# A graph kernel's third stage: the attention mask is added by GpSimd instead of TensorE, and VectorE takes its operations in another order

## The chip, the cores and the metric

The kernel runs on one core of a Trainium2 chip. The metric is the device time of one execution in microseconds; the time of a kernel is the median of its runs. A trace is one profiled execution. Its engines are TensorE (PE for the products, PEld for the weight loads), VectorE (DVE), ScalarE (ACT), GpSimd (POOL) and SyncE (SP).

## The reference

Four graph layers, each with a layer norm and a relu ahead of it and a residual sum behind it, run over x of shape (64, 128, 256): 64 graphs of 128 nodes with 256 features, and one adjacency matrix for all. The change lies in the third layer, a graph attention of four heads and then of one:

```python
Wh = jnp.einsum('bnf,hfo->bhno', x, W)
f1 = jnp.einsum('bhno,ho->bhn', Wh, a[:, :O])
f2 = jnp.einsum('bhno,ho->bhn', Wh, a[:, O:])
e = f1[:, :, :, None] + f2[:, :, None, :]
e = jnp.where(e > 0, e, LEAKY_ALPHA * e)
e = jnp.where(adj[None, None] > 0, e, NEG_INF)
attn = jax.nn.softmax(e, axis=-1)
return jnp.einsum('bhnm,bhmo->bhno', attn, Wh)
```

The four heads' results go through an elu into a second attention of one head (`W_out`), then an elu, a two-layer network with a residual, and a layer norm. The fourth layer is one more attention of one head.

## The kernel before, in words

x stays in SBUF. The work goes in groups of two graphs (G = 2), 32 groups, in three loops of steps: the first layer, the second, and the third and fourth together (`step2`, from about 547 us on). In the third loop each engine has its own list of operations for a step. A step works on six groups at once: group t begins (flag `f`: features, scores, exponentials, projection), group t-1 is at the heads' attention (`m`), t-2 at the output product (`o2`), t-3 at the last attention (`l`), t-4 at the small network (`e`), t-5 in the fourth layer (`s`). So steps 5 to 31 have all of it, the first steps less. The order of work on an engine is the order in which it is written; engines meet at semaphores.

What the change touches, in a step, for the group that begins:

- VectorE makes `left` and `right` out of the features f1 and f2 (the last of them at L884) and releases `lr_step`. TensorE's `scores` waits for it. For each of the two graphs it first multiplies a unit matrix with `hide2` (L1601), a tile with -3e38 where there is no edge and 0 elsewhere, for all four heads, and then adds `left` times `right` (L1604) in the same PSUM bank. Both products of one kind come first, then both of the other.
- ScalarE's `scores_out(c)` (L1175) copies a bank through a leaky relu into the SBUF tile `probs[:, c]` (128 x 4 x 128) and releases `scores2`.
- VectorE's `soft(c)` (L798) waits for `scores2` and takes the four heads' maxima; ScalarE's `exp_scores(c)` (L1181) takes the exponentials.

VectorE's order around it: `elu_head(1)`, `soft(0)`, the moments of y (L917), `soft(1)`, statistics of the next group's x (L280), `low_head(0)` (L793), their moments (L295), `low_head(1)`, then the fourth layer's residual `last_features` (L834), the norm's products (L933) and its sum into x (L941), which needs GpSimd's `bias_pool`, and further on `last_moments` (L828), `elu_head(2)` (L788), `normalise(1)` and `elu_head(3)`. `low_head(i)` subtracts from a head's tile its rounded copy that ScalarE's `high_head(i)` (L1169) made, so that TensorE can multiply in two parts; both of its inputs are in SBUF.

GpSimd in a step: it adds eps to y's variance (L536), takes its power (L538), adds a row to x (`bias_pool`, L354, 128 x 512), then four small operations for the next group's norm (L309 to L315), and four for the fourth layer's.

ScalarE, after `scores_out`: `high_head(0)`, the fourth layer's copy, the last attention's copy p3T (L1239), `high_head(1)`, `exp_scores(0)`, an exponential of the last attention (L1250), `exp_scores(1)`, the fourth layer's exponentials, `project_out(0)` and `(1)`, `exp_head(2)` (L1162), the next group's norm (L325), `exp_head(3)`, `high_head(2)`, and the copy p4T (L1142) that TensorE's `last_attend` (L1667) reads.

TensorE, after `scores`: two output products (L1560), the last attention's transposes (L1617), `project(0)` (L1532), `attend_last` (L1624), two heads, an output product, `project(1)`, `last_attend` (L1667), `first_ffn` (L1633).

Of the kernel before, what the change touches and what calls it, by code (L numbers as in the profile page):

```python
# [17 lines left out]
ALU = mybir.AluOpType  # L18
# [6 lines left out]
G = 2  # L25
# [26 lines left out]
def run_steps(eng, groups, step, turn=2, deepest=3, begun=-2):  # L52


    for t in range(begun, groups + deepest):
        step(Step(t, t % turn, groups))


def positive(n):

    return not isinstance(n, int) or n > 0


def build_program(nc, x, adj, L0_gnn_Wq, L0_gnn_bq, L0_gnn_Wk, L0_gnn_bk, L0_gnn_Wv, L0_gnn_bv, L0_gnn_Wo,
# [10 lines left out]
    with ctx:  # L75
        def sb(name, shape, dt=FP32):
            return ctx.enter_context(nc.sbuf_tensor(name, shape, dt))

        def sem(name):
            return ctx.enter_context(nc.semaphore(name))  # L80
# [18 lines left out]
        ident_bf = sb("ident_bf", [N, N], BF16)  # L99
# [5 lines left out]
        hide2 = sb("hide2", [N, 4, N], BF16)  # L105
# [29 lines left out]
        probs = sb("probs", [N, 4, 4, N])  # L135
# [82 lines left out]
        bank = [ctx.enter_context(nc.psum_tensor(f"bank{i}", [N, 512], FP32)) for i in range(8)]  # L218
# [42 lines left out]
        def pre_group(k, at, lag):  # L261


            there, g, p = at.group(lag)
            if there:
                return not early(k, g), k, g, p
            return k < 2 and isinstance(g, int) and NG <= g < NG + 2, k + 1, g - NG if isinstance(g, int) else g, p
# [21 lines left out]
        def moments_dve(k, at):  # L289
            there, k, g, p = pre_group(k, at, -2)  # L290
            if not there:
                return
            s = pre[k]
            for c in range(G):
                last = nc.vector.bn_aggr(mv[:, p, c, :], st[:, p, c, :])  # L295
            last.then_inc(s.stats, 1)
# [52 lines left out]
        def bias_pool(pool, k, at, row):  # L349
            there, g, p = at.group(0)  # L350
            if not there:
                return
            pool.wait_ge(pre[k].h, g + 1)
            nc.gpsimd.tensor_tensor(x_group(g), x_group(g), row[:, :, :].broadcast_to([N, G, D]), ALU.add).then_inc(pre[k].bias, 1)  # L354
# [40 lines left out]
        s2_full = sem("s2_full")  # L395
        scores2 = sem("scores2")
        soft2 = sem("soft2")
        soft2n = sem("soft2n")
        exp2 = sem("exp2")
        pT2_full = sem("pT2_full")  # L400
# [80 lines left out]
        @block.sync  # L481
        def _(sp):
            sp.dma_start(consts[:, 0:N + 5], shape_consts[:, 0:N + 5]).then_inc(ident_loaded, 16)
            sp.dma_start(x_group(0), x_d[:, 0:G, :]).then_inc(x_loaded[0], 16)
            for i, w in enumerate((L0_gnn_Wq, L0_gnn_Wk, L0_gnn_Wv, L0_gnn_Wo)):
                sp.dma_start(raw[:, i], w.rearrange("(c p) d -> p c d", p=N)).then_inc(w_loaded[i], 16)
            sp.dma_start(x_group(1), x_d[:, G:2 * G, :]).then_inc(x_loaded[1], 16)
            sp.dma_start(bo_row[:, 0, :], L0_gnn_bo.partition_broadcast(N)).then_inc(rows_loaded, 16)
            for p in range(2):
                sp.wait_ge(x_loaded[p], 16)  # L490
                sp.dma_start(x_group(2 + p), x_d[:, (2 + p) * G:(3 + p) * G, :]).then_inc(x_loaded[p], 16)
            for dst, src in LATER_LOADS:
                sp.dma_start(dst, src).then_inc(later_loads_done, 16)
            for i in range(2, NG // 2):
                for p in range(2):
                    sp.wait_ge(x_loaded[p], i * 16)
                    sp.dma_start(x_group(i * 2 + p), x_d[:, (i * 2 + p) * G:(i * 2 + p + 1) * G, :]).then_inc(x_loaded[p], 16)
            for g in range(NG):
                sp.wait_ge(pre[PHASES - 1].x, g + 1)
                sp.dma_start(out_d[:, g * G:(g + 1) * G, :], x_group(g)).then_inc(out_stored, 16)  # L500
            sp.wait_ge(out_stored, NG * 16)


        @block.gpsimd
        def _(pool):
            nc.gpsimd.memset(pow_half[:, :], -0.5)
            nc.gpsimd.memset(eps_tile[:, :], LN_EPS)
            nc.gpsimd.memset(minus_one[:, :], -1.0)
            nc.gpsimd.memset(ones[:, :], 1.0)
            nc.gpsimd.memset(wf_hi[:, :, :].bitcast(FP32), 0.0)  # L510
            nc.gpsimd.memset(wf_lo[:, :, :].bitcast(FP32), 0.0)
            nc.gpsimd.memset(ones_r[:, :].bitcast(FP32), 1.0)
            nc.gpsimd.memset(wh_f[:, :, :], 0.0).then_inc(pool_setup, 1)
            pool.wait_ge(pool_setup, 1)

            def step0(at):
                if isinstance(at.t, int) and at.t == 0:
                    pool.wait_ge(dve_setup, BO_DONE)
                bias_pool(pool, 0, at, bo_row)
                pre_pool(pool, 0, at)  # L520

            run_steps(pool, NG, step0)
            if PHASES > 1:
                pool.wait_ge(late_setup, LATE_DONE)

                def step1(at):
                    bias_pool(pool, 1, at, degb_row)
                    pre_pool(pool, 1, at)

                run_steps(pool, NG, step1, begun=0)  # L530
            if PHASES > 2:
                def step2(at):
                    there, g, p = at.group(4)
                    if there:
                        pool.wait_ge(y_step, g * 3 + 3)
                        nc.gpsimd.tensor_tensor(var_y[:, :], mv_y[:, :, 1], eps_tile[:, :], ALU.add).then_inc(y_norm, 1)  # L536
                        pool.wait_ge(y_norm, g * 2 + 1)
                        nc.gpsimd.tensor_tensor(rstd_y[:, :], var_y[:, :], pow_half[:, :], ALU.pow).then_inc(y_norm, 1)  # L538
                    bias_pool(pool, 2, at, beta_row)
                    pre_pool(pool, 2, at)  # L540
                    last_pre_pool(pool, at)

                run_steps(pool, NG, step2, deepest=4, begun=0)
# [4 lines left out]
        def _(dve):  # L548
# [229 lines left out]
            def step2(at):  # L778
                f, g, p = at.group(0)
# [4 lines left out]
                s, gs, _ = at.group(5)  # L784
# [6 lines left out]
                def low_head(i, gm):  # L791
                    dve.wait_ge(hd2_hi, gm * 4 + i + 1)
                    nc.vector.tensor_tensor(headsT_lo[:, i].rearrange("p k c n -> p k (c n)"), em[:, i % 2],  # L793
                                            headsT_hi[:, i].rearrange("p k c n -> p k (c n)").bitcast(FP32), ALU.subtract).then_inc(hd2_lo, 1)

                def soft(c):
                    dve.wait_ge(scores2, g * 2 + c + 1)
                    nc.vector.tensor_reduce(negtop2[:, c, :], probs[:, c], AX.X, ALU.max, negate=True).then_inc(soft2, 1)  # L798

                def normalise(c):  # L800
# [30 lines left out]
                def last_features():  # L831
                    dve.wait_ge(h3_ready, gs + 1)
                    xs = x_all[:, gs * G:(gs + 1) * G, F3:D]
                    nc.vector.tensor_tensor(xs, xs, h3[:, :, 0:F3], ALU.add)  # L834
# [75 lines left out]
                    elu_head(1)  # L910
                if e:
                    dve.wait_ge(y_step, ge * 3 + 2)
                if f:
                    soft(0)
                if e:
                    for c in range(G):
                        last = nc.vector.bn_aggr(mv_y[:, c, :], st_y[:, c, :])  # L917
                    last.then_inc(y_step, 1)
                if f:
                    soft(1)  # L920
                pre_dve(dve, 2, at)
                stats_written(dve, 2, at)
                if m:
                    low_head(0, gm)
                moments_dve(2, at)
                if m:
                    low_head(1, gm)
                if s:
                    last_features()
                if e:  # L930
# [52 lines left out]


            run_steps(dve, NG, step2, deepest=5, begun=0)


# [305 lines left out]
        def _(pe):  # L1293
# [204 lines left out]
            def step2(at):  # L1498
                f, g, p = at.group(0)
# [4 lines left out]
                s, gs, _ = at.group(5)  # L1504
# [91 lines left out]
                def scores():  # L1596
                    pe.wait_ge(lr_step, g * 4 + 4)
                    if positive(g):
                        pe.wait_ge(whs_ready, g * 4)
                    for c in range(G):  # L1600
                        nc.tensor.matmul(bank[1 + c][:, :], ident_bf[:, :], hide2[:, :, :], start=True, stop=False)  # L1601
                    for c in range(G):
                        rows = slice(c * 32, (c + 1) * 32)
                        nc.tensor.matmul(bank[1 + c][:, :], left[rows, :], right[rows].rearrange("p h n -> p (h n)"),  # L1604
                                         start=False, stop=True).then_inc(s2_full, 1)

                def scores_last():
                    pe.wait_ge(wh2_dve, gl * 2 + 2)
# [101 lines left out]
                if f:  # L1710
                    scores()
# [80 lines left out]
```

## Time and profile before

| | |
|---|---|
| time, median of three runs | 1422.06 us (1419.46 to 1422.16) |
| profiled execution | 1423.5 us, span from first to last instruction 1421.7 us |
| TensorE busy (products; weight loads) | 1371.7 us (96%); 1225.1 us (86%) |
| VectorE, ScalarE, GpSimd busy | 1136.5 us (80%), 1012.5 us (71%), 355.7 us (25%) |
| mean granted clock of TensorE | 0.995 |
| chain that ended last | TensorE 77%, ScalarE 14%, VectorE 3%, GpSimd 1% |

A busy TensorE is not a TensorE at its peak, since products overlap and their ends are modelled. The chain that ended last is followed back from the last instruction: at each point to what released it, or to the operation before it on the same engine. Spans on GpSimd are rough.

### The profile page before, as it was taken

What the parts mean: (1) busy time and instruction counts of PE and PEld (TensorE: products, weight loads), DVE (VectorE), ACT (ScalarE), POOL (GpSimd) and SP (SyncE); (2) the same over time, 40 slices, a digit from 0 to 9 for tenths busy, and PEclk for the clock granted to TensorE, in tenths of its full rate; (3) what the DMA queues carried; (4) which work ended last, traced back from release to release, by engine and by line L of the source; (5) the groups of instructions that cost most, each with busy time, mean ns of one, the idle gap of its engine ahead of it and who ended that gap; (6) DMA issues with size and microseconds to landing.
All of it is one profiled execution on the core that took longest, in us unless ns stands there. A gap on an engine that the chain in (4) does not pass through costs nothing.

```text
span 1421.7 us, 32325 instructions
## 1 busy us (share of the span) xinstructions
PE 1371.7 (96%) x11584; PEld 1225.1 (86%) x11653; DVE 1136.5 (80%) x2732; ACT 1012.5 (71%) x3245; POOL 355.7 (25%) x684
## 2 busy tenths in 40 slices
PE   8999999999989998999999999999999999999996
PEld 7888888888869996889889888988898889888984
DVE  5788888776769886678888888888888888888775
ACT  4778888888865555767777777777777777777643
POOL 2122222211226662212121221221212212212111
PEclk9999999999999999999999999999999999999999
DMA  7600000000000000000000000000000000000000
GB/s 252 173 8 2 2 2 2 2 2 2 2 1 2 1 1 1 1 2 9 9 9 16 9 9 16 9 16 9 8 16 9 9 16 9 16 9 9 16 16 23
DMA packets 23999, 25.67 MB, mean 18 GB/s; under 512 B 1952, under 2 KB 23200, under 8 KB 23712
## 3 DMA queue, kind: packets, MB, share of 16 engines
q1 hardware_dynamic: 23120, 23.54, 5.2%
q8 instruction: 93, 1.52, 0.4%
q14 instruction: 66, 0.54, 0.1%
q10 hardware_dynamic: 720, 0.07, 0.0%
HBM read 15.21 MB, written 8.39 MB: 17 GB/s over the span
## 4 chain that ended last, share of the span: by engine, by line
PE 77%; ACT 14%; issue 4%; DVE 3%; POOL 1%; ACTq 0%; POOLq 0%; DVEq 0%
PE bank L1560 10%; PE bank L1532 7%; PE bank L1463 6%; PE bank L1346 6%; PE bank L1545 4%; PE bank L1369 4%; PE bank L1447 4%; PE bank L1316 4%; PE bank L1633 3%; PE bank L1592 3%; PE bank L1354 3%; PE bank L1434 2%; PE bank L1425 2%; ACT probs L1181 2%; PE bank L1650 2%
## 5 line engine op out<-in xcount | busy, mean ns | idle before, releaser
L1013 ACT ACTIVATE probs<-bank,negtop 128x128 f32<-128x128 f32 x512 | 185.6, 413 | 48.5 <-DVE negtop L718 48.5
L1560 PE MATMUL bank<-wout_hi,headsT_hi 128*128 128x258 f32 x512 | 153.3, 299 | 0.0
L1560 PE MATMUL bank<-wout_lo,headsT_hi 128*128 128x258 f32 x512 | 144.7, 283 | 0.0
L1560 PE MATMUL bank<-wout_hi,headsT_lo 128*128 128x258 f32 x512 | 144.6, 282 | 0.0
L1545 PE MATMUL bank<-probsT,whs 128*128 128x128 f32 x1024 | 136.2, 276 | 0.2 <-ACT probsT L1189 0.2
L309 POOL TENSOR_TENSOR var_eps<-mv,eps_tile 128x2 f32<-128x2 f32 x96 | 35.0, 365 | 404.8 <-DVE mv L295 404.8
L1013 ACT ACTIVATION_READ_ACCUMULATOR probs<-bank,negtop 128x1 f32 x512 | 129.2, 252 | 0.0
L1545 PEld LDWEIGHTS bank<-probsT,whs 128*128 128x128 f32 x1024 | 124.3, 192 | 0.9 <-ACT probsT L1189 0.4
L793 DVE TENSOR_TENSOR headsT_lo<-em,headsT_hi 128x512 fp32r<-128x512 f32 x128 | 110.9, 866 | 6.7 <-ACT headsT_hi L1169 5.5
L536 POOL TENSOR_TENSOR var_y<-mv_y,eps_tile 128x2 f32<-128x2 f32 x32 | 6.8, 211 | 433.1 <-DVE mv_y L917 433.1
L1532 PE MATMUL bank<-wh_hi,hT_hi 128*128 128x512 f32 x256 | 107.2, 419 | 4.1 <-ACT whs L1155 2.0
L325 ACT ACTIVATE h<-x_all,shift,rstd 128x256 f32<-128x256 f32 x192 | 105.0, 597 | 4.3 <-POOL shift L315 4.3
L1560 PEld LDWEIGHTS bank<-wout_hi,headsT_hi 128*128 128x128 f32 x512 | 96.8, 189 | 7.4 <-issue 7.4
L1532 PE MATMUL bank<-wh_hi,hT_lo 128*128 128x512 f32 x256 | 101.6, 397 | 0.0
L1532 PE MATMUL bank<-wh_lo,hT_hi 128*128 128x512 f32 x256 | 101.5, 397 | 0.0
L1181 ACT ACTIVATE probs<-probs,negtop 128x128 f32<-128x128 f32 x256 | 99.4, 392 | 0.7 <-DVE negtop L798 0.7
L715 DVE TENSOR_REDUCE negtop<-bank 128x4 f32<-128x512 f32 x128 | 87.7, 685 | 13.0 <-PE bank L1434 13.0
L1560 PEld LDWEIGHTS bank<-wout_lo,headsT_hi 128*128 128x128 f32 x512 | 97.3, 190 | 0.0
L1560 PEld LDWEIGHTS bank<-wout_hi,headsT_lo 128*128 128x128 f32 x512 | 96.7, 189 | 0.0
L788 DVE SCALAR_TENSOR_TENSOR em<-em,bank 128x512 f32<-128x512 f32 x128 | 86.8, 680 | 11.0 <-ACT em L1162 10.8
L1169 ACT CAST headsT_hi<-em 128x512 fp32r<-128x512 f32 x128 | 80.8, 632 | 3.5 <-DVE em L788 1.7
L1369 PE MATMUL bank<-consts,probs 128*128 128x128 f32 x512 | 74.9, 279 | 6.2 <-ACT probs L1013 3.6
(247 smaller groups left out, 4551.9 us busy)
## 6 DMA issues: line engine op xcount, KB each, us to landing
x_all<-in_x SPq DMA_DIRECT2D x32, 256.0 KB, 2.9
out_x<-x_all SPq DMA_DIRECT2D x32, 256.0 KB, 2.1
wh<-in_L_gnn_W_heads SPq DMA_DIRECT2D x2, 512.0 KB, 9.6
a_heads<-in_L_gnn_a_heads SPq DMA_DIRECT2D x1, 1024.0 KB, 12.5
wout<-in_L_gnn_W_out SPq DMA_DIRECT2D x1, 1024.0 KB, 11.6
raw<-in_L_gnn_W SPq DMA_DIRECT2D x1, 512.0 KB, 4.1
ffn<-in_L_gnn_w SPq DMA_DIRECT2D x2, 256.0 KB, 7.4
probsT<-in_L_gnn_Wq SPq DMA_DIRECT2D x1, 256.0 KB, 3.6
```

The costliest lines, as they stand in the source:

```text
L325: last = nc.scalar.activation(h[:, p, c, :], x_all[:, bass.ds(g * G + c, 1), :].rearrange("p a d -> p (a d)"), ACT.Relu, bias=shift[:, p, ...
L715: nc.vector.tensor_reduce(negtop0[:, r, :], bank[4 + r][:, :].rearrange("p (k n) -> p k n", k=4), AX.X, ALU.max, negate=True).then_inc(top ...
L788: nc.vector.scalar_tensor_tensor(em[:, i % 2], em[:, i % 2], 1.0, bank[3 + i % 2][:, :].rearrange("p (k n) -> p k n", k=KC), ALU.min, ALU. ...
L793: nc.vector.tensor_tensor(headsT_lo[:, i].rearrange("p k c n -> p k (c n)"), em[:, i % 2], headsT_hi[:, i].rearrange("p k c n -> p k (c n) ...
L1013: last = nc.scalar.activation(probs[:, r, i, :], bank[4 + r][:, i * N:(i + 1) * N], ACT.Exp, bias=negtop0[:, r, i:i + 1], scale=float(DH) ...
L1181: last = nc.scalar.activation(probs[:, c, hh, :], probs[:, c, hh, :], ACT.Exp, bias=negtop2[:, c, hh:hh + 1], accum_out=sum2[:, c, hh:hh + 1])
L1346: last = nc.tensor.matmul(dst[:, o * G * N:(o + 1) * G * N], w[:, k, o * N:(o + 1) * N], src[:, k].rearrange("p c n -> p (c n)"), start=(k ...
L1369: last = nc.tensor.transpose(bank[2 + r % 2][:, k * N:(k + 1) * N], probs[:, r, k, :], ident)
L1463: last = nc.tensor.matmul(dst[:, c * D:(c + 1) * D], src[:, pb, k, c, :], w[:, first + k, :], start=(k == 0 and src is hT1_hi and w is w1T ...
L1532: last = nc.tensor.matmul(bank[1 + half][:, :], src[:, k, c, :], w[:, k, 2 * half:2 * half + 2, :].rearrange("p h o -> p (h o)"), start=(k ...
L1545: last = nc.tensor.matmul(bank[3 + i % 2][:, (o * G + c) * N:(o * G + c + 1) * N], whs[:, pm, c, i * D + o * N:i * D + (o + 1) * N], probs ...
L1560: last = nc.tensor.matmul(bank[5 + c][:, 0:D + 2], src[:, i, o, c, :], w[:, k, :], start=(k == 0 and src is headsT_hi and w is wout_hi), s ...
```

## The change

The mask product leaves `scores`, and the score product now starts the bank by itself. GpSimd gets, at the head of its step, for each of the two graphs a wait for `scores2`, then probs = probs + hide2 in place (an f32 tile plus a bf16 tile), and releases a new semaphore `masked2`, for which `soft` waits instead of `scores2`. The mask is thus added behind the leaky relu. In VectorE's step `soft(0)` moves behind `low_head(0)` and `soft(1)` behind `low_head(1)`.

```diff
@@ gpsimd, step2
                 def step2(at):
+                    scored, gf, _ = at.group(0)
+                    if scored:
+                        for c in range(G):
+                            pool.wait_ge(scores2, gf * 2 + c + 1)
+                            nc.gpsimd.tensor_tensor(probs[:, c], probs[:, c], hide2[:, :, :], ALU.add).then_inc(masked2, 1)
                     there, g, p = at.group(4)
@@ vector, step2
                 def soft(c):
-                    dve.wait_ge(scores2, g * 2 + c + 1)
+                    dve.wait_ge(masked2, g * 2 + c + 1)
@@
-                if f:
-                    soft(0)
                 if e:
                     for c in range(G):
                         last = nc.vector.bn_aggr(mv_y[:, c, :], st_y[:, c, :])
                     last.then_inc(y_step, 1)
-                if f:
-                    soft(1)
                 pre_dve(dve, 2, at)
                 stats_written(dve, 2, at)
                 if m:
                     low_head(0, gm)
+                if f:
+                    soft(0)
                 moments_dve(2, at)
                 if m:
                     low_head(1, gm)
+                if f:
+                    soft(1)
                 if s:
                     last_features()
@@ tensor, scores
                     for c in range(G):
-                        nc.tensor.matmul(bank[1 + c][:, :], ident_bf[:, :], hide2[:, :, :], start=True, stop=False)
-                    for c in range(G):
                         rows = slice(c * 32, (c + 1) * 32)
                         nc.tensor.matmul(bank[1 + c][:, :], left[rows, :], right[rows].rearrange("p h n -> p (h n)"),
-                                         start=False, stop=True).then_inc(s2_full, 1)
+                                         start=True, stop=True).then_inc(s2_full, 1)
```

## Rows read from the trace of the kernel before

**Rows 1.** Busy time of each engine by stretch, full steps of the third stage:
```profile
core 0: us, PE busy (x) PEld busy (x) DVE busy (x) ACT busy (x) POOL busy (x), PEclk, DMA share, GB/s
630.00:1340.00 710.00, 699.14 (x5265) 635.41 (x5292) 607.94 (x1479) 525.29 (x1543) 158.20 (x296) 1.00 0.03 11
```

**Rows 2.** Chain in order of time: start, us, engine and line:
```profile
1032.46 0.71 PE bank L1667 x4
...
1058.34 0.71 PE bank L1667 x4
```

**Rows 3.** Timeline, weight loads: start, us, engine, line, operation [idle before]:
```profile
1042.51 0.11 PEld L1601 LDWEIGHTS bank<-hide,ident_bf 128*128 128x128 bf16 x2 [0.21 <-DVE right L884]
1043.05 0.18 PEld L1604 LDWEIGHTS bank<-right,left 32*128 32x128 f32 x2 [0.42 <-issue]
```

**Rows 4.** Timeline of ScalarE in the same step:
```profile
1044.32 0.59 ACT L1175 ACTIVATE probs<-bank 128x512 f32<-128x512 f32 x1
...
1045.28 0.63 ACT L1169 CAST headsT_hi<-em 128x512 fp32r<-128x512 f32 x1
...
1048.07 0.63 ACT L1169 CAST headsT_hi<-em 128x512 fp32r<-128x512 f32 x1
...
1055.46 0.59 ACT L1162 ACTIVATE em<-bank 128x512 f32<-128x512 f32 x1
...
1057.40 0.63 ACT L1169 CAST headsT_hi<-em 128x512 fp32r<-128x512 f32 x1
```

**Rows 5.** Timeline of VectorE in the same step:
```profile
1045.18 0.68 DVE L798 TENSOR_REDUCE negtop<-probs 128x4 f32<-128x512 f32 x1
1045.77 0.24 DVE L917 BATCH_NORM_AGGREGATE mv_y<-st_y 128x2 f32<-128x6 f32 x2
1045.93 0.65 DVE L798 TENSOR_REDUCE negtop<-probs 128x4 f32<-128x512 f32 x1
1046.50 0.74 DVE L280 BATCH_NORM_STATS2 st<-x_all 128x6 f32<-128x256 f32 x2
1047.27 1.58 DVE L793 TENSOR_TENSOR headsT_lo<-em,headsT_hi 128x512 fp32r<-128x512 f32 x1
...
1048.93 0.65 DVE L793 TENSOR_TENSOR headsT_lo<-em,headsT_hi 128x512 fp32r<-128x512 f32 x1
1049.51 0.41 DVE L834 TENSOR_TENSOR x_all<-x_all,h 128x256 f32<-128x256 f32 x1
1049.85 0.87 DVE L933 SCALAR_TENSOR_TENSOR probsT<-probsT,mv_y,gamma_row 128x256 f32<-128x256 f32 x2
1050.75 0.88 DVE L941 SCALAR_TENSOR_TENSOR x_all<-probsT,rstd_y,x_all 128x256 f32<-128x256 f32 x2
...
1055.59 0.24 DVE L828 BATCH_NORM_AGGREGATE mv_last<-st_last 128x2 f32<-128x6 f32 x2
1056.08 0.69 DVE L788 SCALAR_TENSOR_TENSOR em<-em,bank 128x512 f32<-128x512 f32 x1 [0.25 <-ACT em L1162]
```

**Rows 6.** Timeline of GpSimd in the same step:
```profile
1046.09 0.20 POOL L536 TENSOR_TENSOR var_y<-mv_y,eps_tile 128x2 f32<-128x2 f32 x1 [14.05 <-DVE mv_y L917]
1046.37 0.69 POOL L538 TENSOR_TENSOR rstd_y<-var_y,pow_half 128x2 f32<-128x2 f32 x1
1047.02 1.28 POOL L354 TENSOR_TENSOR x_all<-x_all,beta_row 128x512 f32<-128x512 f32 x1
```

**Rows 7.** GpSimd's L354 in this stage: duration ns min/median/max, first and last start:
```profile
L354 POOL TENSOR_TENSOR x_all<-x_all,beta_row x32: 1267/1291/1642, 542.1 to 1331.6; 128x512 f32<-128x512 f32 x32
```

**Rows 8.** Timeline of VectorE and GpSimd at two places of early steps:
```profile
593.32 0.69 DVE L793 TENSOR_TENSOR headsT_lo<-em,headsT_hi 128x512 fp32r<-128x512 f32 x1 [0.32 <-ACT headsT_hi L1169]
...
593.35 1.22 POOL L311 TENSOR_TENSOR rstd<-var_eps,pow_half 128x2 f32<-128x2 f32 x1
...
598.66 0.69 DVE L804 TENSOR_TENSOR probs<-probs,rsum 128x512 f32<-128x512 f32 x1
...
598.88 1.63 POOL L354 TENSOR_TENSOR x_all<-x_all,beta_row 128x512 f32<-128x512 f32 x1 [3.76 <-ACT h L325]
```

**Rows 9.** Chain in order of time, step 0:
```profile
554.10 3.19 ACT probs L1181 x16
```

More of the change, by code:

```diff
@@ L397, in build_program @@
         soft2 = sem("soft2")
+        masked2 = sem("masked2")
         soft2n = sem("soft2n")
```

## The prediction

> **What bounds the kernel now.** I read the page first, for the busy shares and the chain that ended last (the table above): TensorE leads both. The busy times by stretch then show the third stage's full steps, where TensorE works 699 of 710 us, so it has hardly a gap [rows 1]. The chain in order of time shows what a step is: the products of `last_attend` (L1667) start at 1032.46 and again at 1058.34, so a step takes 25.88 us; they read p4T, which ScalarE copies as the last of a row of operations that the chain passes through, right behind `high_head(2)` [rows 2]. (From here on times in this step are given without the leading 10, so 58.34 is 1058.34.) A step is thus a ring: from p4T through TensorE to the head scores, on to `attend_last`, then through ScalarE (`exp_scores(1)`, `project_out`, `exp_head`, `high_head(2)`) back to p4T. VectorE and GpSimd are beside it, and what matters is how much room they have. 27 steps (5 to 31) are of this kind.
>
> **What the removed products are worth.** The first weight load of the mask product is at 42.51, right after VectorE's `right` released it, that of the score product at 43.05 [rows 3]. The score product needs the same release, so it moves up by 0.54 us, and everything behind it on TensorE with it, unless something else holds the ring. If nothing did, 27 x 0.54 = 14.6 us would be gained. `scores_out` on ScalarE does not come earlier: it starts at 44.32 behind ScalarE's own work, with no wait [rows 4].
>
> **The room on VectorE.** The next thing on the ring that VectorE must deliver is `elu_head(2)` (L788 at 56.08), which ScalarE's `high_head(2)` (L1169 at 57.40) reads [rows 4, 5]. VectorE reaches it at 55.59 + 0.16 (two aggregations, as from 45.77 to 45.93) = 55.75 and waits for ScalarE. It takes 0.69 and a handover 0.03 (ScalarE's L1162 ends at 56.05, L788 starts at 56.08), so it could be late by 57.40 - 0.72 - 55.75 = 0.93 us before the step gets longer, and by 0.39 before any of the 0.54 is lost. Call VectorE's lateness at L941 (50.75 before) L: the step changes by L - 0.93, and never by less than -0.54. No VectorE operation between L941 and L788 has a wait in the rows, so L arrives in full.
>
> **What the added work costs: where the sum is decided.** The mask adds are two tensor_tensor of 128x512 on GpSimd in each step. The nearest row is `bias_pool` (L354), same engine, shape and operation: 1.28 us [rows 6]. The mask operand is bf16, which no GpSimd row of that size has. Below I bound it by 1.28 x 6/8 = 0.96 (cost by bytes read), above by 1.64, the longest L354 [rows 7]; I take 1.28, since it is the same count of elements.
>
> These adds do not only take time on GpSimd. `low_head(0)` (L793) takes 1.58 us and `low_head(1)`, the same operation, 0.65 [rows 5]. The long one issues at 47.27, while L354 runs from 47.02 to 48.30, and ends 0.55 behind it. So a VectorE operation with two inputs in SBUF stands still until GpSimd's big operation is through. The reverse holds too: L354 issued at 598.88 under VectorE's L804 (598.66 to 599.35) takes 1.63 and ends 1.16 behind it; the power operation L311 issued at 593.35, 0.03 behind L793, takes 1.22 and ends 0.56 behind it [rows 8]. An operation with one such input does not stand still: the statistics L280 take 0.74 for two, the second under L354, and `soft` reads one tile. The Trainium skill states this as a rule (SBUF — State Buffer, Who interferes with whom): one read and write port pair is shared, a VectorE operation with two SBUF inputs and a GpSimd operation that reads SBUF exclude each other, and whichever issues first keeps it for the whole instruction. These rows agree (0.65 against 1.58). It speaks against this change, which puts two more such operations into the stretch where VectorE has its own; without that exclusion the sum would be the -14.6 us above, with it the one below.
>
> Now the new order, step by step. `scores_out(0)` ends 44.92; GpSimd starts 0.08 after a release (L917 ends 46.01, L536 starts 46.09): mask 0 from 45.00 to 46.28. VectorE: aggregations from 45.18, statistics (0.77) from 45.34, `low_head(0)` issues at 46.11, with its input from ScalarE ready at 45.91. It stands still until mask 0 is through and ends at 46.83. It was waiting before the second mask issued (46.24), so I let it go first; mask 1 then ends at 46.83 + 1.16 = 47.99. `soft(0)` runs 46.75 to 47.34 (pitch 0.59), the moments 0.15, and `low_head(1)` waits for `high_head(1)` on ScalarE: L1169 ends at 48.70 now, 0.54 earlier behind an earlier TensorE, so 48.16, and VectorE starts at 48.19. GpSimd meanwhile: var_y 47.95 to 48.15, and the power operation rstd_y issues at 48.23, 0.04 behind `low_head(1)`. It stands still, ends at 48.84 + 0.56 = 49.40, and `bias_pool` issues at 49.36 (it starts 0.04 before the other's end, as in [rows 6]). VectorE: `soft(1)` 48.77 to 49.36, then L834, the residual sum, also at 49.36. If L834 goes first (0.41) bias_pool comes next and ends at 49.77 + 1.16 = 50.93 and L933 stands still until then; if bias_pool goes first it ends at 50.64 and L834 stands still. L941 starts at 51.72 or 51.77. L is 0.97 to 1.02, the step changes by +0.04 to +0.09, and 27 steps by +1.1 to +2.4 us. The whole 0.54 gain is thus spent: the maxima are late by nothing that ScalarE notices (`soft(0)` is done at 47.34, its exponentials come behind `high_head(1)`, which ends at 48.16), but the residual chain L834, L933, L941 is.
>
> In the case that GpSimd keeps the port at 46.28, `low_head(0)` ends at 48.08, `low_head(1)` comes at 48.75 and bias_pool at 49.40 + 1.16; L941 is at 51.69, L = 0.94. That is the same answer, so this point does not matter. Nor does a longer mask up to about 1.44, because `low_head(1)` is set by ScalarE at 48.19 and bias_pool by it.
>
> The reordering itself costs nothing: the same VectorE operations, and the two `low_head` stand where the maxima wait for the masks. The wait of GpSimd for `scores2` stands at the head of its step, ahead of y's variance, `bias_pool` and the next group's statistics; y's variance is what was followed above, and behind `bias_pool`, done at 50.93, come only the four small operations of the statistics, whose shift ScalarE's L325 reads between L1162 (55.46) and `high_head(2)`, over 4 us later. No DMA moves, and no queue of SP's or GpSimd's is passed.
>
> **The first five steps.** In steps 0 and 1 the chain goes from the scores through the exponentials [rows 9], with nothing to cover a mask: each pays 1.28 - 0.54 = +0.74 or so. Steps 2 to 4 are TensorE's alone and VectorE has fewer operations: -0.54 each. Together -0.1, taken as nothing.
>
> **The sum.** Profiled execution: 1423.5 us (span 1421.7) + 1.7 (middle of 1.1 and 2.4) = 1425.2. The median shown is 1422.06, 1.4 below that execution, so 1423.8.
>
> **Rivals.**
> *rstd_y gets its two columns first.* It misses by 0.04 us. If the masks take 1.25 instead of 1.28 or `high_head(1)` comes 0.05 later, rstd_y ends at 48.92, bias_pool runs 48.88 to 50.16, L834 stands until 50.46 and L941 starts at 51.29: L = 0.54, -0.39 a step, -10.5 us: 1411.5. For it: the margin is smaller than what I know of the mask's duration. Against it: no L354 of this stage is under 1.27 [rows 7].
> *The mask is much quicker.* At 0.96 (the lower bound) mask 0 ends before `low_head(0)` comes, both masks are through at 46.88, bias_pool at 50.0, L941 starts at 51.12: L = 0.37, the full -0.54, 1407.5. No row is so quick.
> *The mask is slower (the other side).* From 1.44 on, mask 1 is still running when `low_head(1)` comes; then each 0.1 more makes L941 0.2 later. At 1.64, L = 1.37, +0.44 a step, +12 us: 1434. For it: a mixed-type operation that no row shows. Against it: the count of elements is the same.
> *VectorE and GpSimd do not exclude each other here*: 1407.5 as well, since the step cannot gain more than 0.54; the rows above speak against it.
>
> **How the numbers follow.** The forecast (gain spent on the port) 0.47, its own range 1420 to 1428; rstd_y first 0.28; mask much quicker 0.05; no exclusion 0.03; slower mask 0.17. A measurement here tells 0.2% (2.8 us) from no change. The forecast's +1.7 has an error of some 0.1 us a step, that is 2.7 us: of its 0.47, 0.31 lies within 0.2%, 0.14 above, 0.02 below. With the rivals: faster 0.02 + 0.28 + 0.05 + 0.03 = 0.38, same 0.31 (and 0.01 of the slower mask), slower 0.14 + 0.16 = 0.30. The range goes from 1408 to 1434, from the rival with the quick mask to the slow one's bound.
>
> **What the changed profile would show.** Score weight load at 0.05 behind `right`; masks on GpSimd, the first 1.28, the second about 1.75 because it stands under `low_head(0)`, which takes 0.72; VectorE waiting some 0.7 for `high_head(1)` ahead of `low_head(1)`; rstd_y 1.17 instead of 0.69; L834 or L933 stretched by about 1.2 under bias_pool; ScalarE's `high_head(2)` waiting for L788, and VectorE with no wait before it; step 25.9. A step of 25.5 with rstd_y at 0.69 is the first rival; masks alone at over 1.5 the slow one. The prediction is wrong if VectorE reaches L941 at another lateness than 0.9 to 1.0, or if the step's change is not that lateness less 0.93.

## The result, and the profile after

The changed kernel takes 1408.81 us, the median of 5 runs (1407.42 to 1410.8), beside 1422.16 for the kernel before in the same session (5 runs, 1419.46 to 1422.37). The ratio is 0.9908, with a 95% interval of 0.9897 to 0.9918: clearly faster, by 0.9%, where the forecast of 1423.8 us said no change. The profiled execution took 1410.8 us (span 1409.0). Its line numbers are 6 higher than before on VectorE and ScalarE (L793 is now L799, L941 is L947, L788 is L794) and 4 higher on TensorE; L538 is the mask add.

The chain in order of time gives the step: the products of `last_attend` start 25.34 us apart, where it was 25.88 [rows 2]:

```profile
671.11 0.71 PE bank L1671 x4
...
1025.91 0.71 PE bank L1671 x4
...
1051.25 0.71 PE bank L1671 x4
...
1329.78 0.71 PE bank L1671 x4
```

From 671.11 to 1329.78 there are 26 such steps in 658.67 us. Before, the same 26 steps ran from 670.33 to 1342.74, 672.41 us: 13.7 us are gained there. What comes ahead of this stretch is 0.8 us longer and what follows 0.3, so that the span falls by 12.7. The busy times by stretch say the same of TensorE, which now works 684.64 of 690 us; its gaps, 11 us in 710 before [rows 1], are halved:

```profile
core 0: us, PE busy (x) PEld busy (x) DVE busy (x) ACT busy (x) POOL busy (x), PEclk, DMA share, GB/s
630.00:1320.00 690.00, 684.64 (x5209) 627.76 (x5208) 591.48 (x1467) 516.66 (x1518) 221.98 (x351) 1.00 0.03 11
```

In the timeline of one step the score product's weights load 0.06 us behind the end of `right` (L890, 1035.90), after 0.20 of idle time; the mask's stood there before [rows 3]. (From here the times of this step leave out the leading 10, as in the prediction.)

```profile
1035.96 0.18 PEld L1608 LDWEIGHTS bank<-right,left 32*128 32x128 f32 x2 [0.20 <-DVE right L890]
```

GpSimd's timeline shows the two masks and what is queued behind them. Where the prediction had rstd_y (L544) issue 0.04 behind `low_head(1)`, it issues at 41.48 and `low_head(1)` (L799) at 41.63, 0.15 behind it, and rstd_y takes its own 0.70:

```profile
1038.44 1.17 POOL L538 TENSOR_TENSOR probs<-probs,hide 128x512 f32<-128x512 f32 x1 [12.40 <-ACT probs L1181]
1039.56 1.68 POOL L538 TENSOR_TENSOR probs<-probs,hide 128x512 f32<-128x512 f32 x1
1041.21 0.19 POOL L542 TENSOR_TENSOR var_y<-mv_y,eps_tile 128x2 f32<-128x2 f32 x1
1041.48 0.70 POOL L544 TENSOR_TENSOR rstd_y<-var_y,pow_half 128x2 f32<-128x2 f32 x1
1042.14 1.34 POOL L354 TENSOR_TENSOR x_all<-x_all,beta_row 128x512 f32<-128x512 f32 x1
```

As GpSimd's spans are rough, a few hundredths between it and VectorE prove little by themselves. That rstd_y takes 0.70 us and not 1.2 says the same without them, and it holds in every step from 640 to 1330 us: 27 of these operations take 0.70 each.

VectorE in the same step, beside [rows 5]:

```profile
1038.62 0.24 DVE L921 BATCH_NORM_AGGREGATE mv_y<-st_y 128x2 f32<-128x6 f32 x2
...
1039.53 0.69 DVE L799 TENSOR_TENSOR headsT_lo<-em,headsT_hi 128x512 fp32r<-128x512 f32 x1
...
1041.63 0.69 DVE L799 TENSOR_TENSOR headsT_lo<-em,headsT_hi 128x512 fp32r<-128x512 f32 x1 [0.65 <-ACT headsT_hi L1175]
...
1042.83 0.94 DVE L840 TENSOR_TENSOR x_all<-x_all,h 128x256 f32<-128x256 f32 x1
1043.70 0.87 DVE L939 SCALAR_TENSOR_TENSOR probsT<-probsT,mv_y,gamma_row 128x256 f32<-128x256 f32 x2
1044.60 0.88 DVE L947 SCALAR_TENSOR_TENSOR x_all<-probsT,rstd_y,x_all 128x256 f32<-128x256 f32 x2
...
1049.60 0.65 DVE L794 SCALAR_TENSOR_TENSOR em<-em,bank 128x512 f32<-128x512 f32 x1
```

`bias_pool` (L354, 42.14) now comes early enough to be through by 43.48, so that it stretches L840 alone (0.94, alone 0.41). L947 starts at 44.60, 5.98 behind VectorE's first operation after `elu_head(1)`, now the aggregation (38.62); before, with the maxima first there, it was 50.75 - 45.18 = 5.57. So L, the lateness of the residual's last operation, is 0.41, not 0.97 to 1.02. L794 waits for nothing. ScalarE has it in time: the second L1175 below, `high_head(2)`, starts right behind L1168 (the first, ending at 41.59, is `high_head(1)`, which `low_head(1)` waits for), with no wait:

```profile
1040.97 0.62 ACT L1175 CAST headsT_hi<-em 128x512 fp32r<-128x512 f32 x1
...
1049.83 0.59 ACT L1168 ACTIVATE em<-bank 128x512 f32<-128x512 f32 x1
1050.30 0.62 ACT L1175 CAST headsT_hi<-em 128x512 fp32r<-128x512 f32 x1
```

By the prediction's rule the step changes by L - 0.93 = -0.52, with -0.54 as the most; it changed by -0.54 in the step shown and by -0.53 as the mean of the 26. The room is used up with that: by the rule a lateness of 0.39 costs nothing, and L is 0.41. The forecast stood on masks of 1.28 us; by the view of their line (64 of them; duration min/median/max in ns, first and last start) the middle one takes 1.17. The second of a step, which stands under `low_head(0)`, takes longer (1.68 in the step above), and the longest, 2.03, is the first of step 0:

```profile
L538 POOL TENSOR_TENSOR probs<-probs,hide x64: 1157/1170/2030, 553.7 to 1318.1; 128x512 f32<-128x512 f32 x64
```

### The profile page after: what moved, and what is told of

Same layout as the page of the kernel before. It is cut to its first block, busy times and chain, and to the rows that moved or that the text cites. A ratio compares the mean times of both kernels' runs of the same rounds, so it can differ in the third digit from the quotient of the medians.

```text
span 1409.0 us, 32303 instructions
## 1 busy us (share of the span) xinstructions
PE 1364.2 (97%) x11589; PEld 1222.4 (87%) x11589; DVE 1125.2 (80%) x2732; ACT 1009.1 (72%) x3245; POOL 431.7 (31%) x748
## 4 chain that ended last, share of the span: by engine, by line
PE 76%; ACT 15%; DVE 5%; issue 4%; POOL 1%; ACTq 0%; DVEq 0%; POOLq 0%
PE bank L1566 10%; PE bank L1538 7%; PE bank L1469 6%; PE bank L1352 6%; PE bank L1551 4%; PE bank L1375 4%; PE bank L1453 4%; PE bank L1322 4%; PE bank L1637 3%; PE bank L1598 3%; PE bank L1360 3%; ACT probs L1187 3%; PE bank L1440 2%; PE bank L1431 2%; ACT h L325 2%
## 5 line engine op out<-in xcount | busy, mean ns | idle before, releaser
L538 POOL TENSOR_TENSOR probs<-probs,hide 128x512 f32<-128x512 f32 x64 | 88.4, 1402 | 401.1 <-ACT probs L1181 401.1
L309 POOL TENSOR_TENSOR var_eps<-mv,eps_tile 128x2 f32<-128x2 f32 x96 | 30.6, 318 | 332.0 <-DVE mv L295 332.0
L799 DVE TENSOR_TENSOR headsT_lo<-em,headsT_hi 128x512 fp32r<-128x512 f32 x128 | 90.8, 710 | 23.4 <-ACT headsT_hi L1175 22.0
L794 DVE SCALAR_TENSOR_TENSOR em<-em,bank 128x512 f32<-128x512 f32 x128 | 85.8, 672 | 4.8 <-ACT em L1168 4.6
L1175 ACT CAST headsT_hi<-em 128x512 fp32r<-128x512 f32 x128 | 80.9, 633 | 4.4 <-DVE em L794 2.9
```

The lines of the kernel that those rows point to most:

```text
L538: nc.gpsimd.tensor_tensor(probs[:, c], probs[:, c], hide2[:, :, :], ALU.add).then_inc(masked2, 1)
L794: nc.vector.scalar_tensor_tensor(em[:, i % 2], em[:, i % 2], 1.0, bank[3 + i % 2][:, :].rearrange("p (k n) -> p k n", k=KC), ALU.min, ALU. ...
```

## The experiments

**Theory:** the mask add, 1.17 us instead of 1.28 because its second operand is bf16, lets rstd_y reach GpSimd's issue ahead of `low_head(1)`; a tenth of a microsecond on GpSimd decides over half a microsecond of the step. **Rivals:** the masks' length doesn't matter, because VectorE has more room than the 0.93 worked out; or the new order on VectorE is what gains. The kernels of the first four experiments ran on one chip, against the kernel before at 1421.18 us (19 runs).

**The mask in f32.** The add reads one f32 mask for all heads, spread over them. One more VectorE operation ahead of the third loop fills it, and it takes the place of the tile `edge`; everything else stays.

```diff
-        edge = sb("edge", [N, N])
+        hide2_f = sb("hide2_f", [N, 1, N])
...
-                            nc.gpsimd.tensor_tensor(probs[:, c], probs[:, c], hide2[:, :, :], ALU.add).then_inc(masked2, 1)
+                            nc.gpsimd.tensor_tensor(probs[:, c], probs[:, c], hide2_f[:, :, :].broadcast_to([N, H2, N]), ALU.add).then_inc(masked2, 1)
...
-                link(nc.vector.tensor_scalar(edge[:, :], adj_f[:, :], 0.0, 0.0, ALU.not_equal, ALU.add, accum_out=edges[:, :]))
+                link(nc.vector.tensor_scalar(t4[:, 0, :], adj_f[:, :], 0.0, 0.0, ALU.not_equal, ALU.add, accum_out=edges[:, :]))
...
+                nc.vector.tensor_scalar(hide2_f[:, 0, :], adj_f[:, :], 0.0, HIDE, ALU.is_le, ALU.mult)
```

> The mask operand becomes an f32 tile of 128x128, broadcast over the four heads, which is the form of bias_pool (f32, broadcast). Theory (the prediction's mechanism with its own mask size): a mask add takes 1.28 us instead of 1.17, the power operation rstd_y then issues behind low_head(1), stands still, and the gain is spent: step 25.9 us, time 1424 us. Rival (the port does not matter, the gain is TensorE's 0.54 alone): step 25.33, time 1409.

1421.53 us, ratio 1.0005 (0.9996 to 1.0015): the whole gain is gone. The view of the line gives the mask's durations:

```profile
L538 POOL TENSOR_TENSOR probs<-probs,hide_f x64: 1277/1300/2170, 550.2 to 1328.7; 128x512 f32<-128x512 f32 x64
```

GpSimd's timeline has rstd_y at 46.68, 0.04 behind `low_head(1)` on VectorE's (46.64), just as the prediction had it; it takes 1.21 (1.19 to 1.24 in all 26 from 640 to 1330), and `bias_pool` is so late that L940 takes 1.90 instead of 0.87:

```profile
1046.68 1.21 POOL L544 TENSOR_TENSOR rstd_y<-var_y,pow_half 128x2 f32<-128x2 f32 x1
1047.86 1.54 POOL L354 TENSOR_TENSOR x_all<-x_all,beta_row 128x512 f32<-128x512 f32 x1
```

```profile
1043.64 0.24 DVE L922 BATCH_NORM_AGGREGATE mv_y<-st_y 128x2 f32<-128x6 f32 x2
...
1046.64 0.69 DVE L800 TENSOR_TENSOR headsT_lo<-em,headsT_hi 128x512 fp32r<-128x512 f32 x1 [0.58 <-ACT headsT_hi L1176]
...
1048.17 1.90 DVE L940 SCALAR_TENSOR_TENSOR probsT<-probsT,mv_y,gamma_row 128x256 f32<-128x256 f32 x2
1050.11 0.48 DVE L948 SCALAR_TENSOR_TENSOR x_all<-probsT,rstd_y,x_all 128x256 f32<-128x256 f32 x1
```

L = 50.11 - 43.64 - 5.57 = 0.90, L - 0.93 = -0.03, and the step is 25.81 (-0.07). The waits show where most of it comes back: ScalarE now stands 2.2 us in all between 1000 and 1300, 12 times, for `elu_head(2)` (the tile waited for and its releaser: total us, times, longest us); the chain has the step:

```profile
ACT headsT_hi L1176 <- DVE em L795: 2.2, 12, 0.2
```

```profile
1056.73 0.71 PE bank L1672 x4
1082.54 0.71 PE bank L1672 x4
```

The step is 0.48 longer than the changed kernel's. Of that, 0.31 lies at `elu_head(2)`: `high_head(2)` starts 0.78 behind the ScalarE operation ahead of it, where it was 0.47. Another 0.16 lies further ahead, where ScalarE's exponentials of the fourth layer (L1141, at 1051.81) start as soon as VectorE's maxima for them (L847) are done at 1051.78. The prediction did not name that delivery; its sum is the same, since what ScalarE waits there it no longer waits at `elu_head(2)`.

This is the kernel that the prediction described, with the mask at about the duration that it took, and it shows what was predicted, no change of the time; L is 0.90, where 0.97 to 1.02 was worked out. It falsifies the rival of more room. What it changed besides the type is the spread over the heads; the next run takes that away.

**The same spread, bf16.**

```diff
-                            nc.gpsimd.tensor_tensor(probs[:, c], probs[:, c], hide2[:, :, :], ALU.add).then_inc(masked2, 1)
+                            nc.gpsimd.tensor_tensor(probs[:, c], probs[:, c], hide2[:, 0:1, :].broadcast_to([N, H2, N]), ALU.add).then_inc(masked2, 1)
```

> The mask operand stays bf16, one head's 128x128, broadcast over the four heads. If bf16 makes the mask add shorter than bias_pool: 1.17 us again, step 25.33, time 1409. If it is the missing broadcast that makes it shorter: 1.28 us, step 25.9, time 1424.

1409.48 us, ratio 0.9918 (0.9902 to 0.9935), step 25.33. The mask takes the same 1.17 as in the changed kernel:

```profile
L538 POOL TENSOR_TENSOR probs<-probs,hide x64: 1157/1170/2030, 552.4 to 1317.7; 128x512 f32<-128x512 f32 x64
```

So it is the operand's type and not its pattern that makes the 0.13 us, and with them the 12 us. The Trainium skill (GPSIMD Engine Reference, Elementwise — side-by-side cycle accounting) puts an add of two f32 tensors at about 2.6 cycles an element; by its 1.2 GHz an estimate for 512 elements is 1.11 us. Here the f32 masks took 1.30 and the bf16 ones 1.17, both longer; the measurement decides.

**A small operation behind the masks.** The masks keep their type; a 128x2 add of no use stands behind them on GpSimd.

```diff
+        spare = sb("spare", [N, G])
...
                             nc.gpsimd.tensor_tensor(probs[:, c], probs[:, c], hide2[:, :, :], ALU.add).then_inc(masked2, 1)
+                        nc.gpsimd.tensor_tensor(spare[:, :], eps_tile[:, :], eps_tile[:, :], ALU.add)
```

> One more GpSimd operation of 128x2 (0.2 us and its start) stands between the masks and y's variance. Theory: rstd_y issues 0.27 us later, behind low_head(1), and stands still until it is through; bias_pool and the residual chain come 0.6 us later: step 25.9, time 1424. Rival (0.2 us on an engine that is busy for 31% is hidden): step 25.33, time 1409.

1419.23 us, ratio 0.9988 (0.9979 to 0.9998). GpSimd's and VectorE's timelines: the added operation takes 0.20, rstd_y comes 0.01 behind `low_head(1)` (45.60 and 45.59), takes 1.24, and L is 49.06 - 42.59 - 5.57 = 0.90, as in the run with f32:

```profile
1045.18 0.20 POOL L540 TENSOR_TENSOR spare<-eps_tile 128x2 f32<-128x2 f32 x1
...
1045.60 1.24 POOL L546 TENSOR_TENSOR rstd_y<-var_y,pow_half 128x2 f32<-128x2 f32 x1
```

```profile
1042.59 0.24 DVE L923 BATCH_NORM_AGGREGATE mv_y<-st_y 128x2 f32<-128x6 f32 x2
...
1045.59 0.69 DVE L801 TENSOR_TENSOR headsT_lo<-em,headsT_hi 128x512 fp32r<-128x512 f32 x1 [0.64 <-ACT headsT_hi L1177]
...
1049.06 0.48 DVE L949 SCALAR_TENSOR_TENSOR x_all<-probsT,rstd_y,x_all 128x256 f32<-128x256 f32 x1
```

The step is 25.82, and over the steps from 640 to 1330 rstd_y takes 1.25 in the median (0.70 at least). The same loss in a step comes without touching the masks: it is the place of rstd_y before or behind `low_head(1)` that decides. 0.20 us on GpSimd, which is idle for 12.40 us of a step ahead of the masks, costs 0.49.

**GpSimd's mask with the old order of VectorE.** The maxima go back ahead of the aggregations.

```diff
+                if f:
+                    soft(0)
                 if e:
...
+                if f:
+                    soft(1)
                 pre_dve(dve, 2, at)
...
                     low_head(0, gm)
-                if f:
-                    soft(0)
                 moments_dve(2, at)
...
                     low_head(1, gm)
-                if f:
-                    soft(1)
```

> GpSimd adds the mask, VectorE keeps the order of before (maxima ahead of the low parts). Theory: soft(0) and soft(1) wait for the masks and everything on VectorE stands behind them, then low_head(0) meets bias_pool: L941's counterpart is 1.16 us late against before, step 25.87 + 0.23 = 26.1, time 1428. Rival (order does not matter, ScalarE needs the maxima late enough): step 25.33, time 1409.

1427.22 us, ratio 1.0047 (1.0032 to 1.0062). VectorE's timeline has the maxima standing for the masks, 1.00 and 0.21, everything behind them late, and `low_head(1)` again under `bias_pool` (1.33):

```profile
1045.88 0.68 DVE L794 SCALAR_TENSOR_TENSOR em<-em,bank 128x512 f32<-128x512 f32 x1
1047.57 0.69 DVE L804 TENSOR_REDUCE negtop<-probs 128x4 f32<-128x512 f32 x1 [1.00 <-POOL probs L538]
...
1048.62 0.69 DVE L804 TENSOR_REDUCE negtop<-probs 128x4 f32<-128x512 f32 x1 [0.21 <-POOL probs L538]
...
1050.00 1.33 DVE L799 TENSOR_TENSOR headsT_lo<-em,headsT_hi 128x512 fp32r<-128x512 f32 x1
...
1053.23 0.48 DVE L947 SCALAR_TENSOR_TENSOR x_all<-probsT,rstd_y,x_all 128x256 f32<-128x256 f32 x1
```

VectorE is free for the maxima at 45.88 + 0.60 = 46.48, so L = 53.23 - 46.48 - 5.57 = 1.18 and L - 0.93 = +0.25; the step is 26.10, +0.22. The reordering is what makes the change a gain at all.

The next three ran together on another chip (the kernel before: 1420.97 us, 13 runs).

**The new order alone.** The kernel before, mask on TensorE, with VectorE's new order (the four lines of the change's diff in VectorE, and no other).

```diff
-                if f:
-                    soft(0)
                 if e:
...
-                if f:
-                    soft(1)
                 pre_dve(dve, 2, at)
...
                     low_head(0, gm)
+                if f:
+                    soft(0)
                 moments_dve(2, at)
...
                     low_head(1, gm)
+                if f:
+                    soft(1)
```

> The kernel before with VectorE's new order alone, the mask on TensorE. Theory (TensorE and ScalarE set the step, VectorE has 0.93 us of room): VectorE comes earlier, since low_head(0) no longer meets bias_pool, and the step stays 25.87: time 1422. Rival (the reordering brings the gain): step 25.3 to 25.5, time 1408 to 1413.

1423.12 us, ratio 1.0017 (1.0007 to 1.0026); the step is 25.87, as before. L is 50.79 - 44.81 - 5.57 = 0.41, for `low_head(1)` waits 1.17 for ScalarE:

```profile
1044.81 0.24 DVE L915 BATCH_NORM_AGGREGATE mv_y<-st_y 128x2 f32<-128x6 f32 x2
...
1048.34 0.69 DVE L793 TENSOR_TENSOR headsT_lo<-em,headsT_hi 128x512 fp32r<-128x512 f32 x1 [1.17 <-ACT headsT_hi L1169]
...
1050.79 0.88 DVE L941 SCALAR_TENSOR_TENSOR x_all<-probsT,rstd_y,x_all 128x256 f32<-128x256 f32 x2
```

The order gains nothing by itself: TensorE, with its mask product, holds the step. It costs 1.8 us in steps 0 and 1 (20.38 and 18.60 us instead of 19.64 and 17.57), where the maxima are on the chain: in step 0 the first of them stand behind the statistics (L280, 0.74), in step 1 behind a `low_head(0)` that waits 1.02 for ScalarE.

**Nobody adds the mask.** The masks of the heads' scores are left out of the computation altogether; the maxima wait for `scores2`, in the new order.

```diff
-                    scored, gf, _ = at.group(0)
-                    if scored:
-                        for c in range(G):
-                            pool.wait_ge(scores2, gf * 2 + c + 1)
-                            nc.gpsimd.tensor_tensor(probs[:, c], probs[:, c], hide2[:, :, :], ALU.add).then_inc(masked2, 1)
...
-                    dve.wait_ge(masked2, g * 2 + c + 1)
+                    dve.wait_ge(scores2, g * 2 + c + 1)
```

> The changed kernel without the mask adds: nobody adds the mask to the heads' scores, the maxima wait for ScalarE's copy. Theory (TensorE's 0.54 us is the whole gain to be had and the masks cost the full steps nothing): full steps 25.33 as in the changed kernel, the first five steps 0.54 shorter each than before instead of +0.1 in all: time 1406. Rival (the masks still cost VectorE time on the ring): full steps of 25.2 or less, time 1402 or less.

1407.52 us, ratio 0.9908 (0.9892 to 0.9925), and the step, by the chain, is 25.33:

```profile
1048.96 0.71 PE bank L1666 x4
1074.29 0.71 PE bank L1666 x4
```

A kernel without any mask has the step of the changed one, so the masks, 2.8 us of GpSimd in a step (38.44 to 41.24), cost nothing there, and 0.54 is all that TensorE can give: the floor of the prediction. The time is 1.5 us above the expected 1406, because steps 0 and 1 take 20.22 and 18.03 us, 0.58 and 0.46 longer than before and not 0.54 shorter. Most of that is the new order's price there, which the run before this one measured at 1.8. In step 0, besides, the earlier scores gain nothing: VectorE comes to the first maxima at 554.01 only, behind L891 and the statistics, without a wait for the scores.

**The first two steps as before.** Steps 0 and 1 keep TensorE's mask product, the wait of `soft` for `scores2` and the old order, the other 30 are those of the change.

```diff
+EARLY = 2
...
-                    if scored:
+                    if scored and gf >= EARLY:
...
+                    by_pe = isinstance(g, int) and g < EARLY
+                    if by_pe:
+                        for c in range(G):
+                            nc.tensor.matmul(bank[1 + c][:, :], ident_bf[:, :], hide2[:, :, :], start=True, stop=False)
...
-                                         start=True, stop=True).then_inc(s2_full, 1)
+                                         start=not by_pe, stop=True).then_inc(s2_full, 1)
```

> The changed kernel, but in steps 0 and 1, where the chain goes through the exponentials, TensorE adds the mask and VectorE keeps its order of before. Theory: these two steps get back to 19.64 and 17.57 us from 20.86 and 18.07, the rest stays: 1.7 us less than the changed kernel, 1407. Rival (they are lengthened by something else): 1409.

1404.87 us, ratio 0.9891 (0.9876 to 0.9905), the best version so far; step 25.33, and steps 0 and 1 take 18.09 and 17.03. The early steps are counted from score product to score product. The one that ends step 1 has no mask product ahead of it any more, so step 1 is shorter than the 17.57 of before by 0.54. Step 0 is shorter than the 19.64 of before by 1.55, though nothing in it was changed. The chain of step 0 shows why: the 12 products of `project(1)` take 3.06 us, and the busy times by stretch give a granted clock of 1.00 for them, that is 2.4 GHz:

```profile
555.53 3.06 PE bank L1547 x12
```

```profile
555.50:558.60 3.10, 3.07 (x14) 2.50 (x15) 1.19 (x1) 1.06 (x2) 0.64 (x1) 1.00 0.00 0
```

In the changed kernel the same products take 4.61 in step 0, and 3.06 in step 1. Its chain goes through the first mask there, which takes 2.04 us because it stands under VectorE's L896, two operations with two inputs in SBUF each (552.33 to 554.68 in VectorE's timeline):

```profile
553.67 2.04 POOL probs L538
...
560.24 4.61 PE bank L1538 x12
...
580.69 3.06 PE bank L1538 x12
```

In the kernel before they took 4.62, at a granted clock of 0.63 in the stretch from 557.80 to 562.40: mostly the lower level, 1.2 GHz. To see whether that is chance, both kernels ran once more, side by side on one chip (the kernel before: 1421.14 us, 7 runs).

**The changed kernel beside.** It has no edit.

> The changed kernel once more, on one chip with the next, so that the two can be told apart: 0.991 of the kernel before. Its product project(1) of step 0 follows an idle stretch of 3.9 us and ran at 1.2 GHz: 4.6 us again if that comes from the idle stretch.

1407.70 us (1407.56 to 1407.88), ratio 0.9910 (0.9894 to 0.9927).

**The version with the first two steps as before, beside.** The same edit as above, whose core is:

```diff
+EARLY = 2
...
-                    if scored:
+                    if scored and gf >= EARLY:
```

> The kernel with steps 0 and 1 as before. If only the removed masks count: 1.7 us less than the changed kernel on the same chip, and project(1) of step 0 takes 4.6 us as in the kernel before, whose idle stretch ahead of it is as long (2.2 us). If the faster clock of that product (3.06 us in the first look) is this kernel's own: 3.2 us less.

1405.15 us (1403.56 to 1405.39), ratio 0.9889 (0.9875 to 0.9904). The runs of the two don't overlap; the gap is 2.6 us, between the two expected values. `project(1)` of step 0 takes 4.62 in the one and 3.08 in the other again, as the chains show (first the changed kernel):

```profile
556.93 4.62 PE bank L1538 x12
```

```profile
556.79 3.08 PE bank L1547 x12
```

By the profiles, steps 0 and 1 are 3.8 us shorter than the changed kernel's, 1.5 of it these products; 0.54 goes to the mask product ahead of step 0's score product. That makes 3.2. The rest of the difference to 2.6 is less than what varies ahead of the third stage, where the kernels are alike: the changed kernel's first score product is at 552.46 in one profiled execution and at 549.15 in the other.

Why the level is the upper one there stays open: TensorE is idle for 1.80 us ahead of these products in this version and for 1.79 in the kernel before, most of whose products ran at the lower one, and for 3.54 in the changed kernel. (The expectations above counted from the start of the last product, hence their 2.2 and 3.9.) The level differs from kernel to kernel in the other runs too: the same products take 4.41 without any mask, 4.56 with the order alone, and 5.50 with the f32 mask, the spread bf16 mask and the small operation. This moves a time by up to 2.4 us, but in step 0 only, and the full steps compared above come behind it.

## Why the prediction was wrong

**The step that failed** is the size of one term, in "What the added work costs": "I take 1.28, since it is the same count of elements". The mask measured 1.17, between the bounds of 0.96 and 1.64. The bf16 operand, which the prediction saw and set aside, is what made it shorter. The error is 0.11 us an operation; it moved the outcome by 12 us, because the prediction's own order had rstd_y only 0.04 behind `low_head(1)`. With 1.17 it comes 0.15 ahead. The run with the f32 mask at 1.30 has just the 0.04 and takes 1421.53. The prediction's own sign of being wrong, another lateness at L941 than 0.9 to 1.0, was there: 0.41.

**What happened instead** is the mechanism of the first rival, "rstd_y gets its two columns first", which had a chance of 0.28 and 1411.5 us. It came out further: L is 0.41 rather than 0.54, because `bias_pool` was through earlier, so nearly the whole 0.54 is kept (0.53 in the mean of the 26 steps) and not 0.39. The chance for the rival was too low for what its text said: the margin was smaller than what was known of the mask's duration, and the rows that spoke against it were of another type of operand. The rival that the two engines do not exclude each other gives nearly the same time and is excluded by the rows: L840 takes 0.94 and the second mask 1.68.

**What held.** The removed products gave 0.54, as the run without any mask shows for itself. The rule for the room, a step that changes by L - 0.93 with -0.54 as the most, met five measured points within 0.04: L 0.41 gave -0.54 (changed), 0.90 gave -0.07 and -0.06 (f32 mask, small operation), 1.18 gave +0.22 (old order), and with TensorE's product kept 0.41 gave 0 (order alone). VectorE and GpSimd exclude each other. `low_head(0)`, waiting when mask 0 ended, went first: it issued at 39.53, the second mask at 39.56, and that mask took 1.68 where 1.75 was expected. The Trainium skill (SBUF — State Buffer, Who interferes with whom) has the port pair held for the whole instruction by whichever issues first; 39.53 before 39.56 agrees, and so do the runs with 46.64 before 46.68 and 45.59 before 45.60, where rstd_y is the one that stands. One place does not: rstd_y issues at 41.48, ahead of `low_head(1)`, and runs to 42.18, but `low_head(1)` at 41.63 takes its 0.69. So this operation of 128x2 stands still for another, but does not hold VectorE up, and the measurement decides. `low_head(1)` waited 0.65 for ScalarE (0.7 expected), and `soft` was late by nothing that ScalarE noticed.

**The first five steps** came to -0.1 as a sum and +0.1 as measured, 103.37 us against 103.26, but not step by step: +1.22, +0.50, -0.51, -0.55, -0.55, where +0.74 twice and -0.54 three times were forecast. In step 0 the mask on the chain is stretched to 2.04 us under VectorE's L896, which the prediction did not look at and which also keeps the earlier scores from gaining their 0.54 there. And "The reordering itself costs nothing" failed for steps 0 and 1: by the run with the order alone its price there is 1.8 us, and the run without any mask has +0.58 and +0.46 of the +1.22 and +0.50.

**The sum as it is:** the 26 steps give 658.67 - 672.41 = -13.7, the stretches ahead of and behind them +0.8 and +0.3, together -12.7 between the profiled executions (1410.8 and 1423.5). Of the +0.8, 0.7 lies ahead of step 0's score product, a stretch that differed by 3.3 us between the two profiled executions of the changed kernel. Between the medians the change is 1408.81 - 1422.16 = -13.4.

## What to carry to other kernels

Where two engines exclude each other, lay their issue times side by side and look for the pairs that lie closest; an order that hangs on less than the uncertainty of one duration is a coin to toss, and the forecast has to be given as two outcomes with even chances, not as the one that the middle value picks. An operation on an idle engine is not free if something small and urgent is queued behind it: 0.2 us on GpSimd cost 0.5 us a step here. Work moved to an engine that is hidden in the steady steps should stay where it was in the first ones, where nothing hides it: undoing it there was worth 2.6 us here, part of it clock, whose cause is open.

## What the runs showed of the hardware

An f32 add of 128x512 on GpSimd takes 1.17 us with a bf16 second operand and 1.30 with an f32 one, both spread over the heads (1157/1170 and 1277/1300 ns, minimum and median of 64). A power operation of 128x2 on GpSimd that issues 0.01 to 0.04 us behind a VectorE operation of 128x512 with two inputs in SBUF takes 1.21 to 1.24 us instead of 0.70; one that issues 0.15 ahead of it does not lengthen it (0.69). TensorE's granted clock in the first products after a gap was 0.63 in one kernel and 1.00 in another with the same 1.8 us of idle time ahead; the version with the first two steps as before and the changed kernel, profiled twice each, gave the products the same time both times (3.06 and 3.08; 4.61 and 4.62). The cause is open.
